# Rotary attention: exponentials of narrow steps taken for two heads at once, and the copy of each unit's values moved to GpSimd

**Profile.** The page is one execution under the profiler, slowest core; times in us unless marked ns, Lnnn a source line. Parts: engine busy times, 40 slices in busy tenths (PEclk is TensorE's granted clock), DMA queues, the critical chain, the costliest instruction groups (busy, mean ns, idle before and its releaser), DMA issues. The chain is left out here.

```text
span 1864.4 us, 41477 instructions
## 1 busy us (share of the span) xinstructions
PE 1763.0 (95%) x13884; PEld 1005.7 (54%) x13945; DVE 1322.1 (71%) x3905; ACT 1149.9 (62%) x2671; POOL 611.8 (33%) x955
## 2 busy tenths in 40 slices
PE   6689999999988899999999999999999999999988
PEld 3333333333334466666666666666666666666643
DVE  6888888888727767667666666666666666666754
ACT  5448887878863456656666666666666666666522
POOL 6612322332232233333333333333333333333311
PEclk9779999999999999999999999999999999999999
DMA  4501111111110200100100100100100100100011
GB/s 124 156 2 45 44 33 39 46 40 30 27 38 35 72 22 24 46 23 23 45 23 23 45 23 23 45 23 23 45 23 23 45 23 23 45 23 23 31 40 40
DMA packets 61863, 71.17 MB, mean 38 GB/s; under 512 B 8098, under 2 KB 50882, under 8 KB 61734
## 3 DMA queue, kind: packets, MB, share of 16 engines
q1 hardware_dynamic: 61318, 68.49, 11.9%
q10 hardware_dynamic: 416, 1.25, 0.3%
HBM read 36.84 MB, written 11.56 MB: 26 GB/s over the span
## 5 line engine op out<-in xcount | busy, mean ns | idle before, releaser
L1473 POOL TENSOR_SCALAR room<-room,b_rden 128x768 f32<-128x768 f32 (+7 forms) x512 | 375.1, 745 | 747.3 <-DVE b_rden L1561 743.7
L1553 DVE CUSTOM_DVE_ANT_0 room<-ps,band 128x768 f32<-128x768 f32 (+7 forms) x512 | 386.8, 755 | 185.7 <-PE ps L1663 133.0
L1505 ACT ACTIVATE room<-room,b_neg_max 128x768 f32<-128x768 f32 (+7 forms) x512 | 398.6, 778 | 66.9 <-DVE b_neg_max L1557 61.9
L723 DVE TENSOR_REDUCE row_max<-ps 128x1 f32<-128x512 f32 (+2 forms) x576 | 361.2, 682 | 58.7 <-PE ps L783 55.5
L1516 ACT COPY probsT<-ps 128x512 f32<-128x512 f32 (+3 forms) x384 | 203.6, 530 | 277.5 <-PE ps L1674 277.3
L1674 PEld LDWEIGHTS ps<-identf,room 128*128 128x128 f32 x2304 | 262.4, 141 | 198.3 <-issue 118.6
L685 ACT ACTIVATE probs<-ps 128x512 f32<-128x512 f32 (+3 forms) x768 | 321.0, 508 | 66.3 <-PE ps L805 63.4
L1674 PE MATMUL ps<-identf,room 128*128 128x128 f32 x2304 | 351.2, 279 | 2.6 <-ACT probsT L1516 2.0
L1663 PE MATMUL ps<-pair_qk 64*128 64x512 f32 (+3 forms) x1536 | 319.1, 520 | 4.2 <-DVE b_max L1553 4.1
L783 PE MATMUL ps<-stack 64*128 64x128 bf16 (+2 forms) x1280 | 182.6, 274 | 35.6 <-DVE row_max L723 18.4
L1571 DVE COPY probsT<-ps 128x512 f32<-128x512 f32 (+3 forms) x384 | 187.9, 489 | 17.1 <-PE ps L1674 16.6
(11 more groups left out here) (175 smaller groups left out, 1700.7 us busy)
## 6 DMA issues: line engine op xcount, KB each, us to landing
batch_xT<-x_normT SPq DMA_DIRECT2D x33, 512.0 KB, 3.0
band<-bias_rows_dram SPq DMA_DIRECT2D x64, 128.0 KB, 2.1
stack<-qk_parts_dram SPq DMA_DIRECT2D x64, 96.0 KB
qk_parts_dram<-room SPq DMA_DIRECT2D x6, 768.0 KB, 4.6
stack<-qk_parts_dram SPq DMA_DIRECT2D x64, 64.0 KB
bias_rows_dram<-bias_rows_once_dram SPq DMA_DIRECT2D x16, 192.0 KB, 3.7
w_pair<-L_attn_b_Wq SPq DMA_DIRECT2D x33, 64.0 KB, 1.9
w_pair<-L_attn_b_Wk SPq DMA_DIRECT2D x33, 64.0 KB, 1.9
```

Source lines behind the costliest of these rows:

```text
L723: dve.reduce_max(dst, src, AX.X).then_inc(p1_max, 1)
L1473: pool.tensor_scalar(p, p, rden[:, t % SLOTS, h:h + 1], 1.0, ALU.mult, ALU.mult).then_inc(norm_done, 1)
L1505: act.activation(p, p, ACT.Exp, bias=mneg[:, t % SLOTS, h:h + 1], scale=1.0 / HD_B, accum_out=den[:, t % SLOTS, h:h + 1]).then_inc(exp_don ...
L1553: dve.tensor_tensor_reduce(out=sc[:, slot, h, 0:w], in0=psS[h][:, 0:w], in1=band[par][:, h, T - w:T], scale=1.0, scalar=LOW, op0=ALU.add, ...
```

**Old kernel.**

| what | value |
|---|---|
| time, median of 3 runs | 1864.84 us (1864.72 to 1866.23) |
| time of the profiled execution | 1866.11 us |
| its span in the profile | 1864.4 us |
| TensorE busy (matmul) | 1763.0 us, 95% |
| VectorE busy | 1322.1 us, 71% |
| ScalarE busy | 1149.9 us, 62% |
| GpSimd busy | 611.8 us, 33% |
| mean granted TensorE clock | 0.983 |

**Reference program.**

```python
q = _apply_rope(q, cos, sin)
k = _apply_rope(k, cos, sin)
att = jnp.einsum('bhqd,bhkd->bhqk', q, k) * scale
att = jnp.where(causal[None, None], att, -jnp.inf)
att = jax.nn.softmax(att, axis=-1)
out = jnp.einsum('bhqk,bhkd->bhqd', att, v)
```

**Patch.** Steps that are at most 256 queries wide (four of the twelve: 2, 3, 10 and 11) put the scores of two heads, 0 and 2, then 1 and 3, side by side in one bank, and ScalarE takes them as one instruction. A unit has 40 exponentials in place of 48. In those steps TensorE does two heads, two places, two heads, two places and the product. All counts of the semaphores follow. The copy of a unit's values (128 x 288 float32) leaves ScalarE, where it stood at the end of the unit before, and is made by GpSimd behind the splitting of the maxima.

```diff
+EXP_HEADS = [[(h,) for h in range(G4)] if CH - off > CH // 2 else [(0, 2), (1, 3)] for _, _, off in SECOND_PASS]
+EXPS_BEFORE = [sum(len(e) for e in EXP_HEADS[:s]) for s in range(STEPS + 1)]
+EXPS = EXPS_BEFORE[STEPS]
-IN_A_STEP = (0, "place", 1, "place", 2, "place", 3, "place", "product")
+IN_A_STEP = {4: (0, "place", 1, "place", 2, "place", 3, "place", "product"), 2: (0, "place", "place", 1, "place", "place", "product")}
...
@@ GpSimd
-                        wait_alone(pool, exp_done, u * (G4 * STEPS) + (G4 * s + 2 * x + 2), g.seen_pool)
-                        block_ = pt[s % 3][:, 2 * x:2 * x + 2, off:off + P]
+                        done = EXPS_BEFORE[s] + (x + 1) * len(EXP_HEADS[s]) // 2
+                        wait_alone(pool, exp_done, u * EXPS + done, g.seen_pool)
+                        heads = slice(2 * x, 2 * x + 2) if len(EXP_HEADS[s]) == G4 else slice(x, G4, 2)
+                        block_ = pt[s % 3][:, heads, off:off + P]
...
                     if n == 3 and not last:
                         split_max(u + 1)
+                        values(u + 1)
...
+            def values(u):
+                if u >= 3:
+                    pool.wait_ge(pv_done, u * STEPS - (2 * STEPS - 1))
+                pool.tensor_copy(vu[u % 3][:, :, :, :].rearrange("p t j w -> p (t j w)"), g.V[:, u * VU:(u + 1) * VU]).then_inc(v_unit, 1)
...
@@ ScalarE
-                if ahead:
-                    values(u + 1, (i + 1) % 3)
...
-                    for h in range(G4):
-                        act.wait_ge(s2_done, u * (G4 * STEPS) + (G4 * s + h + 1))
...
+                    for x, heads in enumerate(EXP_HEADS[s]):
+                        n = u * EXPS + EXPS_BEFORE[s] + x
+                        act.wait_ge(s2_done, n + 1)
...
+                        if len(heads) == 1:
+                            dst, scores = pt[s % 3][:, x, off:CH], ring("scores", n)[:, off:CH]
+                        else:
+                            dst = pt[s % 3][:, x:G4:2, off:CH]
+                            scores = ring("scores", n)[:, 0:2 * (CH - off)].rearrange("p (h q) -> p h q", h=2)
+                        act.activation(dst, scores, ACT.Exp, scale=float(HD_A) ** -0.5).then_inc(exp_done, 1)
...
@@ TensorE
-            def scores2(u, i, s, h):
+            def scores2(u, i, s, x):
...
                 ring_free("scores", n)
-                pe.matmul(ring("scores", n)[:, off:CH], k_side(i, h)[:, kt * P:(kt + 1) * P], q_side(i, h)[:, qc * CH + off:(qc + 1) * CH],
-                          start=True, stop=True).then_inc(s2_done, 1)
+                for at, h in enumerate(heads):
+                    lo = off if len(heads) == 1 else at * (CH - off)
+                    ins = pe.matmul(ring("scores", n)[:, lo:lo + CH - off], k_side(i, h)[:, kt * P:(kt + 1) * P],
+                                    q_side(i, h)[:, qc * CH + off:(qc + 1) * CH], start=True, stop=True)
+                ins.then_inc(s2_done, 1)
```

More of the change, by code:

```diff
@@ L473 @@
 assert TILES % RING == 0
-IN_A_STEP = (0, "place", 1, "place", 2, "place", 3, "place", "product")
-SLOTS_1 = IN_A_STEP.count("place")
+IN_A_STEP = {4: (0, "place", 1, "place", 2, "place", 3, "place", "product"), 2: (0, "place", "place", 1, "place", "place", "product")}
+SLOTS_1 = IN_A_STEP[4].count("place")
 LATER = 7
@@ L508, in second_ring @@
         for s in range(STEPS):
-            order += [("scores", u * (G4 * STEPS) + G4 * s + h) for h in range(G4)]
+            order += [("scores", u * EXPS + n) for n in range(EXPS_BEFORE[s], EXPS_BEFORE[s + 1])]
             if s == 1 and u > 0:
@@ L576, in half @@
                 if not (isinstance(u, int) and u + 3 >= UNITS):
-                    sp.wait_ge(s2_done, G4 * STEPS * (u + 1))
+                    sp.wait_ge(s2_done, EXPS * (u + 1))
                     load_stack(sp, g, u + 3, i)
@@ L639, in normalise @@
                                    rden[:, :, :].unsqueeze(3).broadcast_to([P, TPC, G4, HD_A]), ALU.mult).then_inc(o_norm, 1)
+            pool.wait_ge(g.v_in_place, NC)
+            values(0)
             split_max(0)
@@ L651, in _ @@
         def _(act):
[L652 to L656, removed]
             def o_back(n):
@@ L680, in half @@
                         max_row(u + 1)
-                    for h in range(G4):
-                        act.wait_ge(s2_done, u * (G4 * STEPS) + (G4 * s + h + 1))
-                        if h == 0 and not (first and s < 3):
+                    for x, heads in enumerate(EXP_HEADS[s]):
+                        n = u * EXPS + EXPS_BEFORE[s] + x
+                        act.wait_ge(s2_done, n + 1)
+                        if x == 0 and not (first and s < 3):
                             act.wait_ge(pv_done, u * STEPS + (s - 2))
-                        act.activation(pt[s % 3][:, h, off:CH], ring("scores", u * (G4 * STEPS) + G4 * s + h)[:, off:CH], ACT.Exp,
-                                       scale=float(HD_A) ** -0.5).then_inc(exp_done, 1)
+                        if len(heads) == 1:
[4 more added lines that the diff above has]
+                        act.activation(dst, scores, ACT.Exp, scale=float(HD_A) ** -0.5).then_inc(exp_done, 1)
                     if s == 0 and not first:
@@ L699, in max_row @@
                 act.mul(mrow[:, :], ring("max", u)[0:3 * G4 * NQ, 0:P // 2].bitcast(BF16), -1.0).then_inc(m_row, 1)
-            act.wait_ge(g.v_in_place, NC)
-            act.copy(vu[0][:, :, :, :].rearrange("p t j w -> p (t j w)"), g.V[:, 0:VU]).then_inc(v_unit, 1)
             act.wait_ge(g.split_done, NC)
@@ L799, in ring_free @@
                     pe.wait_ge(m_row, n + 1)
-            def scores2(u, i, s, h):
+            def scores2(u, i, s, x):
                 qc, kt, off = SECOND_PASS[s]
-                n = u * (G4 * STEPS) + G4 * s + h
+                n, heads = u * EXPS + EXPS_BEFORE[s] + x, EXP_HEADS[s][x]
                 ring_free("scores", n)
-                pe.matmul(ring("scores", n)[:, off:CH], k_side(i, h)[:, kt * P:(kt + 1) * P], q_side(i, h)[:, qc * CH + off:(qc + 1) * CH],
-                          start=True, stop=True).then_inc(s2_done, 1)
+                for at, h in enumerate(heads):
[3 more added lines that the diff above has]
+                ins.then_inc(s2_done, 1)
             def weighted(u, i, s, first):
@@ L814, in weighted @@
                 else:
-                    pe.wait_ge(exp_done, u * (G4 * STEPS) + G4 * (s + 1))
+                    pe.wait_ge(exp_done, u * EXPS + EXPS_BEFORE[s + 1])
                 if s == 0:
@@ L840, in half @@
                     place = 0
-                    for what in IN_A_STEP:
+                    for what in IN_A_STEP[len(EXP_HEADS[s])]:
                         if isinstance(what, int):
@@ L894, in _ @@
             weighted(UNITS - 1, (UNITS - 1) % 3, STEPS - 1, False)
-            pe.wait_ge(exp_done, UNITS * G4 * STEPS)
+            pe.wait_ge(exp_done, UNITS * EXPS)
             pe.wait_ge(o_in, 2 * UNITS - 1)
```

**Outcome.** The edit hardly moved the run time (+0.25%).

The changed kernel takes 1871.59 us (median of 10 runs, 1869.60 to 1872.99), the kernel before 1866.95 us (10 runs, 1864.72 to 1868.34). The ratio is 1.0025, with a 95% interval of 1.0015 to 1.0035: slower by 4.6 us, small but clear of noise. Times of one kernel scatter by some us (the 33 runs of the kernel before that go with the experiments lie from 1864.69 to 1872.06 us), so a median can jump while the length of a unit of the attention holds, and the ratios of the experiments aren't the quotients of their medians.

The account below looks back on a forecast made before the run. No engine alone was taken as the bound: TensorE's stream is the path, held for moments by what its in-order products wait for. Saving 0.3 us a unit, 5 us over 16 units, gave 1864.8 - 5 = 1860 us, range 1851 to 1868.

Parts of the forecast that it names:

- The work of TensorE and VectorE stays the same: In the rotary attention, the change was to leave the work of TensorE and VectorE as it was; no time counted.
- The expected gain: Product of step 10 about 0.2 us earlier, the same partly in step 2: 0.3 us a unit, 5 us over 16.
- if TensorE's own work holds both places, nothing is gained: Both places are the products of steps 10 and 2; if TensorE's own work sets their times, the gain is nil.
- the copy gives nothing: Copy's 0.44 us a unit on ScalarE lies where step 0's scores aren't ready; moving it alone gives about nothing.
- The way named for a slower kernel: Steps 2 and 10: last exponential 613 ns, not 385; product 0.23 us later, 7 us, 1872 us; slower by over 0.2%: 0.15.

**Why the prediction was wrong.**

The prediction was 1860 us, with 1851 to 1868 as the range, and 1871.59 us were measured. The main cause of the 4.6 us that the change costs (ratio 1.0025, 1.0015 to 1.0035) is the order of the heads in TensorE's stream. With the order 0, 2, 1, 3 alone in the narrow steps, and neither a paired exponential nor a moved copy, the kernel took 1872.56 us against 1866.37 (ratio 1.0027, 1.0015 to 1.0039), and a unit 27.26 us, as with the whole change (27.25 us); before it was 26.99. With the heads in the order 0, 1, 2, 3 and the first-pass banks grouped in the same way, a unit took 26.94 us and the kernel 1867.09 us (ratio 0.9998, 0.9989 to 1.0007).

- **"The work of TensorE and VectorE stays the same" was the step that failed, for TensorE.** The number and size of the matmuls stay, the time that they take doesn't. Heads 0 and 2 stand on one half of the array's rows and 1 and 3 on the other, and two matmuls of 256 columns on different halves took 0.29 us together, on the same half 0.39 us. Step 2 has a pair of heads on either side of the mask matmul, which takes all rows, and each time the pair's second head joined the half that was already the fuller one (it also had the first pass's matmul of 512 columns): 2 x 0.11 us. Step 11 loses about 0.05 us in the same way with 128 columns. The sum, 0.27 us a unit, is what the units show (26.98 us before and 27.25 after in nearly all of them). The diff had it in plain sight: EXP_HEADS pairs (0, 2) and (1, 3), and whether a head's number is even or odd picks the half. The trace of the kernel before had it too: two 256-wide score matmuls in one row at 0.29 us.
- **In steps 3 and 10 the same order cost nothing,** as no all-row matmul stands between the pairs. In step 10 of the changed kernel the four score matmuls took 0.40 us, no more than two in a row.
- **The expected gain didn't come: in step 10, and in part in step 2, the product was to come 0.2 us earlier behind shorter exponentials, together 0.3 us a unit.** The exponentials did get shorter (ScalarE's busy time in 150 us fell from 122.04 to 116.49 us), but neither product waits for them: they stand behind TensorE's own matmuls. With all four heads issued before the first pass's banks, and so without the loss, the paired exponentials gave 1867.93 us against 1866.37, ratio 1.0003 (0.9994 to 1.0013). From step 2's first scores to its product it was 2.60 us then, and 2.59 before. ScalarE had finished steps 10 and 11 and idled 0.87 us until step 0's scores. The prediction had read the short distance from the zeroing's end (301.22 us) to the product's start (301.37 us) as a dependence; the last score matmul on record ahead of the product had started only 0.16 us before it. The sentence "if TensorE's own work holds both places, nothing is gained" was the case that held.
- **That the copy gives nothing was right.** Moved alone it gave a ratio of 1.0002 (0.9993 to 1.0011), and ScalarE idled in its place.
- **The way named for a slower kernel wasn't the one.** It was a late, wide last exponential that holds up zeroing and product, at 0.46 us a unit. The kernel with only the order of the heads changed has no paired exponential, and its unit is as long as that of the changed kernel (27.26 and 27.25 us). The 1872 us named for this way lie near the measured time by luck.

The Trainium skill, "TensorE: Matmul & The Clock Gate", Part 3, says that matmuls of small contraction on distinct row groups run concurrently. The trace agrees: in the kernel before, two such score matmuls of step 2 started within 0.02 us of each other.

**What to carry to other kernels.**

Where matmuls use half of the array's rows, reordering heads or tiles changes TensorE's time though no matmul is added: between two matmuls that take all rows, count the columns of each half, and take the fuller one. That count, at 0.11 us for 256 columns, gave the length of a unit to 0.01 us in three kernels of this case and to 0.04 us in a fourth. A short gap between a producer's end and a consumer's start isn't a dependence that counts; look at what the consumer's own engine was doing just before. And an engine that waits for another in the very steps where its work is cut, as ScalarE did here, gives the saving back as idle time.

**What was not expected of the hardware.**

The halves don't keep the stream's order between each other. In step 10 of the changed kernel, in the order 0, 2, 1, 3, two matmuls started at 356.79 us within 0.02 us and the other two 0.11 us later: head 2 waited behind head 0 on its half while a later one started on the other. Where only heads 0 and 2 stand in the stream, as ahead of the mask matmul of step 2, the second started 0.11 us behind the first (337.07 and 337.18 us). A window that ends at 356.82 us has only the first two:

```profile
356.79 0.29 PE L819 MATMUL ps<-stack 64*128 64x256 bf16 x2
```

The same page of the Trainium skill ("TensorE: Matmul & The Clock Gate", Part 3) says that matmuls start and end strictly in the program's order; in this trace the starts keep that order within a half only, and the measurement decides. That the overtaking one was head 1 is inferred from the rows that they use, as the trace doesn't name the heads.
